# Waits at the borders between stages, and the low half of an output tile ahead of the residual addition

### What is the reference?

```python
x = x + quantised_matmul(layernorm(x), ctx)             # both operands to 8 bits by scale and zero point
x = x + nf4_ffn(layernorm(x), gate_q, up_q, down_q)     # 4-bit weights, 1792 hidden units, silu(g) * u
x = x + cross_attention(layernorm(x), ctx)              # 32 heads of 128, 8 key heads, q and k RMS-normed,
                                                        # keys = 512 context rows + the 256 own rows
x = x + moe(layernorm(x))                               # shared experts + top 2 of 16 by a softmax router
```

### What was edited?

The reciprocal root takes one refinement with other constants and a last one of higher order, 8 operations in place of 11. The layer norm becomes a generator whose steps can be run between other work; the first one computes the quantisation scalars in its middle. The first key product of the own rows waits for each quarter of the normed rows by itself. A query product and the weight split that it needs move from before attention into its first step. In the feed-forward pairs one product of gate and up comes one decoding term later. In attention the low half of an output tile is issued before the additions of the same step. In the drained steps the first layer norm is spread over the steps and the second one's first statistics come early; the load and both halves of expert 1's weights move behind. Expert 1's elementwise work moves into the middle of the router.

```diff
-RSQRT_SEED = 1597463007.0
+RSQRT_SEED = 1597299968.0
+RSQRT_A, RSQRT_B = 0.5188419818878174, 1.519423484802246
+RSQRT_S = (3.0 / 8.0) ** 0.5
...
@@ -370,6 +372,7 @@
                     if n == 0 and last:
                         sp.wait_ge(q_projected, KVH * GROUP)
                         load_expert(0, 0)
+                    if n == STEPS - 1 and last:
                         load_expert(1, 1)
...
-                    if n in (7, 13) and not has_q:
-                        expert_hi(n // 8, n // 8)
+                    if n == 7 and not has_q:
+                        expert_hi(0, 0)
...
-
+            expert_hi(1, 1)
 
             for k in range(KD):
...
 
-            def project_keys(z, src, banks=(KV0, KV1)):
+            def project_keys(z, src, banks=(KV0, KV1), wait_for=lambda k: None):
                 for h in range(2):
-                    product(banks[h], src, lambda b, k: w_k[b][:, k, h * 512:(h + 1) * 512], range(KD), k_projected)
+                    product(banks[h], src, lambda b, k: w_k[b][:, k, h * 512:(h + 1) * 512], range(KD), k_projected,
+                            wait_for=wait_for if h == 0 else lambda k: None)
...
             transpose_ln(LN_BANK1, 2 * TT)
-            pe.wait_ge(ln_hi, 2 + KD)
-            pe.wait_ge(ln_ready, 2 + KD)
+            def normed(k):
+                pe.wait_ge(ln_hi, 2 + k + 1)
+                pe.wait_ge(ln_ready, 2 + k + 1)
...
-                project_keys(z, own_rows(t))
+                if t == 0:
+                    project_keys(z, own_rows(t), wait_for=normed)
+                else:
+                    project_keys(z, own_rows(t))
...
                 pe.wait_ge(done, 2 * (CT + TT))
-            next_queries(1, 0, range(2))
 
             def score(g, n, has_q):
...
                     score(g, n, has_q)
                     outputs(g, n, first)
+                    if first and n == 0:
+                        next_queries(1, 0, range(2))
                     if h == 0 and has_q:
...
                 step.wait(n)
                 n = step.did(vec.tensor_scalar(y.bitcast(i32), t.bitcast(i32), -1.0, RSQRT_SEED, ALU.mult, ALU.add))
-                for r in range(3):
+                for scale in (-RSQRT_A, RSQRT_S):
                     yield
                     step.wait(n)
-                    n = step.did(vec.scalar_tensor_tensor(t, y, -0.5, y, ALU.mult, ALU.mult))
+                    n = step.did(vec.scalar_tensor_tensor(t, y, scale, y, ALU.mult, ALU.mult))
                     yield
                     step.wait(n)
                     n = step.did(vec.tensor_tensor(t, t, v, ALU.mult))
                     yield
                     step.wait(n)
-                    if r < 2:
-                        n = step.did(vec.scalar_tensor_tensor(y, t, 1.5, y, ALU.add, ALU.mult))
-                vec.scalar_tensor_tensor(y, t, 1.5, y, ALU.add, ALU.mult).then_inc(done, 1)
+                    if scale < 0:
+                        n = step.did(vec.scalar_tensor_tensor(y, t, RSQRT_B, y, ALU.add, ALU.mult))
+                    else:
+                        n = step.did(vec.scalar_tensor_tensor(t, t, -1.25 / RSQRT_S, t, ALU.add, ALU.mult))
+                yield
+                step.wait(n)
+                vec.scalar_tensor_tensor(y, t, 1.875, y, ALU.add, ALU.mult).then_inc(done, 1)
...
 
-            def layernorm(tiles=range(TT), to=xn):
+            def layernorm_steps(tiles, to, middle=lambda: None):
 
                 c = slice(tiles[0], tiles[-1] + 1)
-                n = [step.did(vec.bn_stats(bn[:, t, :], x_res[:, t, :])) for t in tiles]
+                n = []
+                for t in tiles:
+                    n.append(step.did(vec.bn_stats(bn[:, t, :], x_res[:, t, :])))
+                    yield
                 for t in tiles:
                     step.wait(n[t - tiles[0]])
                     last = step.did(vec.bn_aggr(mv[:, t, :], bn[:, t, :]))
+                    yield
+                middle()
                 step.wait(last)
                 n = step.did(vec.tensor_scalar(ln_v[:, c], mv[:, c, 1], LN_EPS, None, ALU.add))
+                yield
                 step.wait(n)
-                run(rsqrt(ln_r[:, c], ln_v[:, c], ln_t[:, c], ln_rstd_ready))
+                yield from rsqrt(ln_r[:, c], ln_v[:, c], ln_t[:, c], ln_rstd_ready)
+                yield
                 nonlocal ln_rstd
                 ln_rstd += 1
                 dve.wait_ge(ln_rstd_ready, ln_rstd)
                 for t in tiles:
                     vec.tensor_scalar(to[:, t, :], x_res[:, t, :], mv[:, t, 0:1], ln_r[:, t:t + 1], ALU.subtract, ALU.mult)\
                         .then_inc(x_normed, 1)
+                    yield
+
+            def layernorm(tiles=range(TT), to=xn, middle=lambda: None):
+                run(layernorm_steps(tiles, to, middle))
...
 
-            dve.wait_ge(quant_loaded, 64)
-            step.did(vec.reciprocal(qp[:, 0:1], quant_in[:, 0:1]))
...
-            step.wait(n)
-            vec.tensor_scalar(qp[:, 5:6], qp[:, 6:7], float(D), None, ALU.mult).then_inc(quant_ready, 1)
+            def quant_params():
+                dve.wait_ge(quant_loaded, 64)
+                step.did(vec.reciprocal(qp[:, 0:1], quant_in[:, 0:1]))
+                step.did(vec.reciprocal(qp[:, 1:2], quant_in[:, 2:3]))
...
+                step.wait(n)
+                vec.tensor_scalar(qp[:, 5:6], qp[:, 6:7], float(D), None, ALU.mult).then_inc(quant_ready, 1)
+
             dve.wait_ge(x_loaded, 16)
-            layernorm()
+            layernorm(middle=quant_params)
...
                 for d in range(TERMS):
                     combine_term(i, 1, d)
-                    if d == 3:
+                    if d == 4:
                         activate(2 * i, 0)
...
                 query_lo(0, h, Q0_BANK[h])
             keys_lo(z, key_tile(0, z), key_tile(1, z), KEY_BANKS[TT + 1])
-            wq_lo(1, 0)
-            wq_lo(1, 1)
 
             def row_maximum(N, n, wait_for):
...
@@ -1381,13 +1406,13 @@
                 S = due(g, n, INVERT, first)
                 if S is not None:
                     invert_sums(S, (n - INVERT) // GROUP % TT)
+                S = due(g, n, OUT, first)
+                if S is not None:
+                    out_lo(S, (n - OUT) // GROUP)
                 for h in range(GROUP):
                     S = due(g, n, ADD + h, first)
                     if S is not None:
                         add_attention(S, (n - ADD - h) // GROUP % TT, h)
-                S = due(g, n, OUT, first)
-                if S is not None:
-                    out_lo(S, (n - OUT) // GROUP)
 
             def attention(g, first=False, has_q=True, has_wq=True):
...
                     negate_maximum(n, m)
+                    if first and n == 0:
+                        wq_lo(1, 0)
+                        wq_lo(1, 1)
...
             attention(KVH - 2, has_wq=False)
             attention(KVH - 1, has_q=False, has_wq=False)
-            expert_lo(1, 1)
+            front, back = layernorm_steps(range(2), xn_last), layernorm_steps(range(2, TT), xn_last)
             for n in range(STEPS, LAST):
                 outputs(KVH - 1, n)
-                if n == STEPS + 6:
+                if n == STEPS + 4:
                     dve.wait_ge(attn_added, STEPS * KVH - 2 * GROUP)
-                    layernorm(range(2), xn_last)
+                if n > STEPS + 4:
+                    for _ in range(3):
+                        next(front, None)
+                if n == LAST - 2:
+                    run(front)
+                    dve.wait_ge(attn_added, STEPS * KVH - GROUP)
+                    next(back)
             dve.wait_ge(attn_added, STEPS * KVH)
-            layernorm(range(2, TT), xn_last)
+            run(back)
             ln_lo(2 + KD, LN_BANK2)
+            expert_lo(1, 1)
...
                 vec.scalar_tensor_tensor(e_h[c % 2], bank[5 + 2 * (c % 2)], INV, e_gate[c % 2], ALU.mult, ALU.mult).then_inc(e_h_ready, 1)
+                def halves():
+                    dve.wait_ge(e_h_hi, e + 1)
+                    vec.tensor_tensor(e_hT[c % 2][1], e_h[c % 2], e_hT[c % 2][0], ALU.subtract).then_inc(e_h_split, 1)
+                    if add:
+                        add_expert(e - 1, lambda t: combine[:, t, bass.ds(e - 1, 1)])
+
+                early = isinstance(e, int) and e == 1
+                if early:
+                    halves()
                 if split:
                     expert_lo(e + 2, (c + 2) % 4)
-                dve.wait_ge(e_h_hi, e + 1)
-                vec.tensor_tensor(e_hT[c % 2][1], e_h[c % 2], e_hT[c % 2][0], ALU.subtract).then_inc(e_h_split, 1)
-                if add:
-                    add_expert(e - 1, lambda t: combine[:, t, bass.ds(e - 1, 1)])
+                if not early:
+                    halves()
 
             expert(0, 0, add=False)
...
                 n = step.did(vec.max_index(top8i[:, t, :], top8[:, t, :], rprob[:, t, :]))
+            dve.wait_ge(consts_ready, 3)
+            expert(1, 1)
```

(24 more changed lines are left out.)

### What does the profiler show before the change?

One profiled execution on the slowest core, in us unless ns is written; L12 is line 12 of the kernel. 1 busy time (PEld: TensorE's weight loads), 2 busy tenths in 40 slices (PEclk: granted clock), 3 DMA queues, 4 the chain that ended last, 5 costly groups with the idle time before them and its releaser, 6 DMA issues.

```text
span 1015.9 us, 14316 instructions
## 1 busy us (share of the span) xinstructions
PE 918.7 (90%) x4248; PEld 448.2 (44%) x4248; DVE 780.9 (77%) x1441; ACT 621.7 (61%) x896; POOL 216.4 (21%) x145
## 2 busy tenths in 40 slices
PE   0798989999989978999999999999998867899998
PEld 0343433444345444454554545454454424344443
DVE  4899798988766455878778887878878775776776
ACT  3675897787446557777676676767566733333331
POOL 0000000000000005544444445454445520000000
PEclk9999999999999989999999999999999998999999
DMA  7522333323201008886767766776688860232201
GB/s 293 174 64 92 102 102 108 96 90 93 73 0 63 1 1 166 166 161 124 166 130 151 158 124 145 165 150 126 118 144 183 170 187 23 72 122 93 93 31 42
DMA packets 221588, 115.86 MB, mean 114 GB/s; under 512 B 203632, under 2 KB 203632, under 8 KB 221552
## 3 DMA queue, kind: packets, MB, share of 16 engines
q1 hardware_dynamic: 221552, 115.41, 47.5%
HBM read 64.01 MB, written 1.05 MB: 64 GB/s over the span
## 4 chain that ended last, share of the span: by engine, by line
issue 60%; POOL 19%; PE 15%; DVE 3%; ACT 1%; DMA 0%; POOLq 0%; SPq 0%; DVEq 0%; ACTq 0%
POOL arena L423 19%; PE psum L723 15%; ACT arena L429 1%; DMA arena<-wo 0%; DVE arena L1451 0%; DVE arena L1372 0%; POOLq L422 0%; DVE bn L1092 0%; DVE arena L1457 0%; SPq L361 0%; DVE arena L1377 0%; DVE arena L1495 0%; DVE arena L1104 0%; DVE arena L1461 0%; ACT arena L691 0%
## 5 line engine op out<-in xcount | busy, mean ns | idle before, releaser
L723 PE MATMUL psum<-arena 128*128 128x512 f16 x2640 | 604.4, 383 | 46.5 <-DVE arena L1364 8.6
L723 PEld LDWEIGHTS psum<-arena 128*128 128x128 f16 (+1 forms) x2640 | 255.2, 98 | 361.9 <-issue 58.9
L423 POOL TENSOR_TENSOR arena<-arena 128x768 f16<-128x768 f32 x128 | 214.9, 1679 | 605.7 <-ACT arena L429 605.7
L429 ACT ACTIVATE arena<-arena 128x768 f16<-128x768 f32 (+2 forms) x212 | 192.9, 925 | 88.5 <-DVE arena L1457 68.8
L656 ACT ACTIVATE arena<-psum,neg_max,rq_now 128x768 f32<-128x768 f32 x128 | 126.6, 989 | 115.4 <-DVE neg_max L1354 112.8
L1345 DVE TENSOR_REDUCE row_max<-psum 128x1 f32<-128x768 f32 x128 | 122.2, 954 | 69.9 <-PE psum L937 69.4
L1131 DVE SCALAR_TENSOR_TENSOR arena<-arena 128x768 f32<-128x768 f32 x168 | 148.9, 953 | 4.6 <-ACT arena L480 4.0
L936 PE MATMUL psum<-arena 128*128 (+1 forms) x384 | 133.0, 382 | 3.2 <-ACT arena L656 3.1
L480 ACT ACTIVATE arena<-arena,curve_b 128x1536 f32<-128x1536 int32 (+1 forms) x84 | 127.7, 1566 | 3.5 <-DVE arena L1131 2.7
L429 ACT ACTIVATE arena<-psum 128x512 f16<-128x512 f32 (+3 forms) x126 | 72.4, 586 | 89.4 <-PE psum L723 70.8
L777 PE MATMUL psum<-arena 128*128 128x512 f32 x224 | 105.8, 628 | 10.9 <-DVE arena L1131 10.9
(11 more groups left out here) (117 smaller groups left out, 557.2 us busy)
## 6 DMA issues: line engine op xcount, KB each, us to landing
arena<-experts SPq DMA_DIRECT2D x20, 768.0 KB, 4.3
arena<-codes SPq DMA_DIRECT2D x14, 768.0 KB, 6.3
arena<-absmax SPq DMA_DIRECT2D x28, 384.0 KB, 5.1
arena<-wq SPq DMA_DIRECT2D x8, 1024.0 KB, 6.0
arena<-wo SPq DMA_DIRECT2D x16, 512.0 KB, 4.6
arena<-ctx_t SPq DMA_DIRECT2D x1, 2048.0 KB, 12.3
arena<-wv SPq DMA_DIRECT2D x1, 2048.0 KB, 17.0
arena<-ctx SPq DMA_DIRECT2D x2, 1024.0 KB, 19.4
```

What stands on the lines that cost most here:

```text
L423: pool.tensor_tensor(lo, probs[n % 2], hi, ALU.subtract).then_inc(probs_split, 1)
L429: nc.scalar.activation(o, i, ACT.Copy, scale=scale).then_inc(done, 1)
L723: m = nc.tensor.matmul(o, lhs(a, k), rhs(b, k), start=first and n == 0, stop=last and n == total - 1)
```

### What were the times without the change?

| what | us |
| --- | --- |
| time, median of 3 runs (range) | 1020.98 (1018.81 to 1023.42) |
| the profiled execution's own time | 1017.93 |
| its span | 1015.9 |
| TensorE matmuls busy | 918.7 (90% of the span) |
| VectorE busy | 780.9 (77%) |
| ScalarE busy | 621.7 (61%) |
| GpSimd busy | 216.4 (21%) |
| transfer of x: issued at, and then to landing | 0.74, 5.9 |
| from one small operation of a reciprocal root to the next | 0.20 |
| one low half of an output tile on VectorE | 0.69 |

### Faster or slower?

Faster: a run takes 2.7% less time than it did.

| what | before | after |
| --- | --- | --- |
| time, median (range) of four runs each on one chip, us | 1020.74 (1018.81 to 1023.42) | 993.81 (991.69 to 994.53) |
| the profiled execution's own time, us | 1017.93 | 994.35 |
| its span, us | 1015.9 | 992.3 |
| TensorE matmuls busy, us | 918.7 | 914.6 |
| VectorE busy, us | 780.9 | 762.2 |

The ratio is 0.9731, with a 95% interval of 0.9704 to 0.9758: the kernel is 27 us faster by the medians, 23.6 us by the two profiled executions. TensorE does the same 4248 matmuls and its busy time fell by only 4.1, so most of what went is its waiting.

The account below looks back on a forecast made before the run. TensorE was taken to set the pace nearly everywhere, so gains come from its waits at the borders between stages. The terms summed to about 19 us: 1020.98 - 19 = 1002 us, between 995 and 1010.

Parts of the forecast that it names:

- The low half ahead of the addition only swaps 0.7 within a step: 1: In attention's steps, issuing the low half before the addition was claimed only to swap 0.7 within a step, worth 1 us.
- The start: At the kernel's start, statistics running while scalars are on their way and a shorter reciprocal root: about 3.3 us earlier.
- the feed-forward loop: Nothing expected there: the step VectorE now reaches earlier still waits for TensorE's up product.
- The first key product: After the feed-forward stage, waiting quarter by quarter instead of 3.59 for all four, behind two shorter roots: 3 us.
- The entry to attention: The wait of 3.21 goes, but the moved query product waits behind score 0 for the weight split: 2 us.
- The end of attention: Spreading the first norm, starting the second's statistics early and moving expert 1's split away: 7.5 us.
- The router: The 3.38 wait is mostly hidden by expert 1's work, but the rest of the router delays expert 2: 2 us.
- The way to slower: In attention, VectorE sits out 0.96 before a low half, addition behind it: 32 tiles lose up to 31 us, near 1033.

### Why was the forecast too high?

**The main cause.** The kernel became 27 us faster (1020.74 to 993.81, ratio 0.9731) where 19 were forecast (1002, range 995 to 1010): it ended just below the range. The largest single piece, 9.7 us in the profiled pair, comes from six groups of attention, in which TensorE had waited for VectorE's low half at step 12 of five groups (0.66 to 0.69 each) and for one of VectorE's additions at step 3 of four (0.86 to 1.62). Two edits take these waits away, the low half ahead of the additions and the reciprocal root with two operations fewer (the forecast counted three), and either is nearly enough: over the six groups the low half moved ahead, alone, brought 8.2 us, the root alone 6.8, both alone 9.4, and the whole change with both undone nothing (342.95 against 342.91). The rest, 12.7 of the profiled pair, comes from the stages outside groups 1 to 7, where the forecast had counted 18: this shortfall hid part of the miss in attention, so that the total came as near as it did is in part luck.

**The step that failed** is "The low half ahead of the addition only swaps 0.7 within a step: 1", together with the root being counted at the borders only. From step 0 of group 1 to the end of the steps the gain was 10.9, not 1. The profile before already held it: the view of waits put 6.4 us of TensorE's waiting in attention down to the addition and 3.4 to the low half, 9.8 together in seven groups and 7.6 in the six; after the change 2.0 and none are left, the 2.0 in the last group.

**Why two small edits overlap.** VectorE is late at two points of most groups, and TensorE waits only for what exceeds its slack. The trace shows how small operations become long. Before the change, the last operation of the root runs over into step 10 (VectorE, start, duration):

```profile
575.94 1.05 DVE L1081 SCALAR_TENSOR_TENSOR rq_next<-rq_t,rq_next 128x8 f32<-128x8 f32 x1
...
581.34 0.68 DVE L1364 SCALAR_TENSOR_TENSOR arena<-psum,arena 128x512 f16<-128x512 f32 x1
```

This is GpSimd's subtraction at the same time:

```profile
575.33 1.64 POOL L423 TENSOR_TENSOR arena<-arena 128x768 f16<-128x768 f32 x1 [2.21 <-ACT arena L429]
```

An operation whose median is 0.17 took 1.05, and ended at 576.99 where GpSimd ended at 576.97. With the shorter root alone the last operation is done a step earlier, ahead of GpSimd's next subtraction (VectorE, then GpSimd):

```profile
568.14 0.16 DVE L1087 SCALAR_TENSOR_TENSOR rq_next<-rq_t,rq_next 128x8 f32<-128x8 f32 x1
```

```profile
569.22 1.65 POOL L425 TENSOR_TENSOR arena<-arena 128x768 f16<-128x768 f32 x1 [2.22 <-ACT arena L431]
```

The low half then comes early enough in either order. With only the low half moved ahead that operation is still caught (1.05), but the addition of 0.75 no longer stands between it and the low half. The same happens at the head of a group. Before, the copy that opens it and GpSimd's subtraction:

```profile
597.14 1.61 DVE L1319 TENSOR_SCALAR rq_now<-rq_next 128x8 f32<-128x8 f32 x1
```

```profile
596.92 1.81 POOL L423 TENSOR_TENSOR arena<-arena 128x768 f16<-128x768 f32 x1 [1.78 <-ACT arena L429]
```

With only the low half moved ahead the copy started ahead of the subtraction, and took a tenth of that:

```profile
597.13 0.17 DVE L1319 TENSOR_SCALAR rq_now<-rq_next 128x8 f32<-128x8 f32 x1
```

```profile
597.49 1.64 POOL L423 TENSOR_TENSOR arena<-arena 128x768 f16<-128x768 f32 x1 [1.73 <-ACT arena L429]
```

These rows are no exceptions. In the six groups before, 25 of the root's operations and copies lasted more than 0.3 us; each began during a subtraction of GpSimd and ended 0.02 to 0.03 us behind it. After the change they are 18. The only operation that began well inside a subtraction and was not held, the one that makes the root's input, reads PSUM (0.16 each time).

That VectorE and GpSimd hold each other up in these rows is read from the traces; no run took GpSimd's subtraction away. The Trainium skill says in "SBUF — State Buffer", section "Who interferes with whom", that a VectorE instruction with two SBUF inputs contends with a GpSimd instruction that reads SBUF, and that "Whoever issues first gets the shared pair for the whole instruction; the other **fully blocks**" (said there of VectorE's modes with two ports). The root's row at 575.94, with both inputs in SBUF, agrees: it ended within 0.02 us of GpSimd's end.

VectorE's busy time over the six groups, the third pair of numbers in these rows, fell by 11.7 us (first before, then after):

```profile
423.65:766.56 342.91, 332.85 (x1771) 173.04 (x1770) 276.24 (x538) 239.18 (x382) 159.44 (x96) 1.00 0.71 143
```

```profile
416.50:749.70 333.20, 330.09 (x1771) 175.29 (x1770) 264.53 (x514) 237.27 (x382) 156.81 (x96) 1.00 0.72 147
```

The 24 operations that are gone are worth 24 x 0.17 = 4.1 of it at their median; the remaining 7.6 is operations that last less long, those of over 0.3 us above all.

**The other terms**, each against the profiled pair:

- The start, where the layer norm's statistics run before the scalars land, was forecast at 3.3. TensorE's first product came 3.16 earlier (22.58 to 19.42), and 2.47 was left at the end of the stage.
- In the feed-forward loop nothing was expected. The steady pairs changed nothing, but the first pairs gave back 1.68. TensorE's down product waits longer in pair 0 and runs slower behind the wait; the likely reason is that the product of gate and up now comes one decoding term later. TensorE before, and after:

```profile
86.74 3.67 PE L784 MATMUL psum<-arena 128*128 128x512 f32 x8 [1.98 <-DVE arena L1203]
```

```profile
86.00 5.19 PE L787 MATMUL psum<-arena 128*128 128x512 f32 x8 [3.71 <-DVE arena L1230]
```

  This edit was not tried by itself. In the traces of the kernels without it that stretch took 105.2 to 105.3, in those with it 106.9 to 108.6.
- The first key product, waited for quarter by quarter, was forecast at 3, with two roots of 0.6 less ahead of it (they are 0.4 shorter), and gave 3.94: its wait fell from 3.59 to 1.33, and its 24 matmuls took 5.34 in place of 7.03, which the sum had left out. The granted clock over the stretch was 1.00 where it had been 0.84.
- The entry to attention, with a query product moved into the first step, was forecast at 2 and gave 2.43, but the moved product is not shown to be the reason. The stretch from the key transposes to step 0 of group 1 took 112.19 before and 109.76 after. With the low half's order and the shorter root alone, and the query product where it was, it took 109.58; with the product moved and those two edits put back, 114.10. These are single executions.
- The end of attention was forecast at 7.5 and gave 5.79. The 4.38 ahead of the last output product fell to 0.86, but the half-speed product behind it (4.40 for 12 matmuls) gained nothing, since its four parts now wait for one addition each and take 4.57 from first to last. The second norm still costs 4.63 of the 5.16.
- The router was forecast at 2 and gave nothing, -0.26 with all that follows. Its wait fell from 3.38 to 2.48 and moved one expert on, behind the rest of the router on VectorE; expert 0's first 24 matmuls took 6.97 in place of 5.81.

**The way to slower** that was named, VectorE sitting out the wait for ScalarE's half with the addition now behind it, exists and is small: 1.9 us of VectorE's waiting in six places from 395 to 800 us, not up to 31.

### What carries over to other kernels?

Read the total of the waits of the engine that sets the pace, by what ended them, before you judge an edit by what it does within one step: two waits of 0.7 to 1.6 that come back in most groups of a long loop were worth more here than any border (9.7 against 5.8). If two edits relieve the same late point, they overlap; do each alone and undo each alone before their gains are written down as a sum. And on a queue that runs beside GpSimd, count for a small operation what it may last when it meets GpSimd's, here up to 1.6 us in place of 0.17.

### What did the runs show of the hardware that was not expected?

VectorE operations on 128x8 elements in SBUF, 0.17 at the median, lasted up to 1.6 us when they started while GpSimd subtracted (1.05 and 1.61 in the rows above), and ended with it; GpSimd's subtraction in turn took 1.81 to 1.88 in place of 1.64 where VectorE's split of weights had started before it.

The granted clock behind the same wait differs from one pass of a loop to the next. In the feed-forward loop TensorE waits 2.1 us in each pair. In the kernel before, the 16 matmuls behind it took 8.83 in the fourth pair; in the kernel before with only the low half's order and the shorter root of the change they took 7.13 there, and 8.83 in the next pair of the same execution:

```profile
167.21 7.13 PE L779 MATMUL psum<-arena 128*128 128x512 f32 x16 [2.10 <-DVE arena L1137]
...
196.47 8.83 PE L779 MATMUL psum<-arena 128*128 128x512 f32 x16 [2.09 <-DVE arena L1137]
```

The granted clock from 165 to 178 us (columns: length, TensorE busy, clock, DMA share, GB/s), before and then in that run:

```profile
165.00:178.00 13.00, 10.90 (x27) 0.87 0.44 121
```

```profile
165.00:178.00 13.00, 10.90 (x35) 1.00 0.44 121
```

The stage took 138.7, 137.0 or 135.3 from the third pair's transposes to those behind it. It took 138.7 in the changed kernel and 137.0 in the changed kernel with only the low half of attention put back behind the additions, whose code in this stage is the same, so single runs differ by 1.7 with no difference in the code. Nor do the outer two levels go with the length of the root: with 11 operations the stage took 138.7 or 135.3, with 9 also. Of the 15 us that the low half's order and the shorter root brought alone, 3.4 lie in this stage in the profiled executions.
